# Router scores by Exp, expert 1's down product in f32r passes, and a new order on VectorE

**Profile.** How to read it: one execution, slowest core, us unless ns; L and a number is a source line. 1 busy time by engine, 2 the same in 40 slices (tenths; PEclk the granted TensorE clock), 3 DMA queues, 4 the chain that set the end, 5 groups by cost and what they waited for, 6 DMA issues and landing times.

```text
span 219.3 us, 2999 instructions
## 1 busy us (share of the span) xinstructions
PE 211.3 (96%) x878; PEld 141.8 (65%) x878; DVE 183.5 (84%) x383; ACT 174.4 (80%) x298; POOL 54.2 (25%) x48
## 2 busy tenths in 40 slices
PE   8989999999989899999999999999999999999993
PEld 8646364476756667676766767676767856675662
DVE  3797989998899968988889878989789798992684
ACT  2898797938879689996899788996799848954872
POOL 1002063222540226222260225321270225100100
PEclk9999999999999999999999999999999999999999
DMA  6990092006300265002900146002920147004701
GB/s 190 354 312 4 20 318 86 1 10 248 140 0 0 84 185 205 3 0 95 357 22 3 55 145 275 0 3 90 288 94 3 51 135 289 0 3 140 304 27 69
DMA packets 10128, 25.27 MB, mean 115 GB/s; under 512 B 1408, under 2 KB 3456, under 8 KB 9984
## 3 DMA queue, kind: packets, MB, share of 16 engines
q1 hardware_dynamic: 9680, 24.81, 32.8%
q10 hardware_dynamic: 432, 0.27, 0.5%
HBM read 22.45 MB, written 2.62 MB: 114 GB/s over the span
## 4 chain that ended last, share of the span: by engine, by line
ACT 34%; PE 20%; DVE 15%; DMA 15%; issue 10%; POOL 3%; SPq 3%; DVEq 0%; POOLq 0%; ACTq 0%
ACT L286 11%; DMA gates<-gate_dram 8%; ACT gated_hi L380 7%; DMA gate_dram<-gate_T 5%; ACT bank L367 5%; DVE h_gated L705 3%; PE bank L1097 3%; PE bank L1048 3%; PE bank L935 3%; POOL x_decay L498 3%; PE bank L937 3%; PE bank L936 3%; ACT silu L356 2%; DMA small<-in_small 2%; ACT gate_sum L319 2%
## 5 line engine op out<-in xcount | busy, mean ns | idle before, releaser
L935 PE MATMUL bank<-x_hi,w_hi 128*128 128x512 f32 x105 | 54.5, 519 | 0.3 <-DVE w_lo L807 0.3
L286 ACT ACT_TABLE_LOAD x38 | 48.8, 1283 | 1.4 <-PEq L1227 0.7
L705 DVE TENSOR_TENSOR h_gated<-bank,gates 128x512 f32<-128x512 f32 x56 | 37.3, 682 | 6.4 <-DMA gates<-gate_dram 4.0
L936 PE MATMUL bank<-x_hi,w_lo 128*128 128x512 f32 x105 | 41.1, 392 | 0.0
L937 PE MATMUL bank<-x_lo,w_hi 128*128 128x512 f32 x105 | 41.1, 391 | 0.0
L367 ACT ACTIVATE bank<-bank 128x512 f32<-128x512 f32 x56 | 32.4, 582 | 10.0 <-PE bank L937 9.3
L1048 PE MATMUL bank<-h_shared,w_down 128*128 128x512 f32 x64 | 30.2, 596 | 0.3 <-DVE h_shared L695 0.2
L1097 PE MATMUL bank<-h_gated,w_down 128*128 128x512 f32 x58 | 29.5, 596 | 0.4 <-DVE h_gated L705 0.4
L935 PEld LDWEIGHTS bank<-x_hi,w_hi 128*128 128x128 f32 x105 | 19.7, 188 | 13.8 <-issue 8.7
L936 PEld LDWEIGHTS bank<-x_hi,w_lo 128*128 128x128 f32 x105 | 19.8, 188 | 10.2 <-issue 7.4
L695 DVE SCALAR_TENSOR_TENSOR h_shared<-silu,bank 128x512 f32<-128x512 f32 x32 | 21.6, 678 | 3.7 <-ACT silu L356 3.4
(11 more groups left out here) (159 smaller groups left out, 375.3 us busy)
## 6 DMA issues: line engine op xcount, KB each, us to landing
gates<-gate_dram SPq DMA_DIRECT2D x32, 512.0 KB, 5.4
out_T<-out_sb SPq DMA_DIRECT2D x7, 256.0 KB, 2.0
x_all<-in_xT SPq DMA_DIRECT2D x1, 1280.0 KB, 9.5
u_in<-in_uD SPq DMA_DIRECT2D x8, 128.0 KB, 3.1
x_all<-in_xT SPq DMA_DIRECT2D x3, 256.0 KB, 4.2
w_raw<-in_r1T SPq DMA_DIRECT2D x1, 512.0 KB, 5.7
w_down<-in_r2T SPq DMA_DIRECT2D x1, 512.0 KB, 7.6
gate_dram<-gate_T SPq DMA_DIRECT2D x8, 64.0 KB
```

Of the source, the lines that this page charges most:

```text
L286: nc.scalar.preload_act_table_set(name)
L705: tt(h_gated[k % NH][:], UP[e][:], gates[g % 2][:, e * N:(e + 1) * N], ALU.mult).then_inc(h_gated_ready, 1)
L935: nc.tensor.matmul(out, w_hi[:, w, :], hi, start=True, stop=False)
L936: nc.tensor.matmul(out, w_lo[:, w, :], hi, start=False, stop=False)
```

**Timings so far.**

| what | value |
|---|---|
| time, median of 3 | 221.77 us (221.04 to 222.25) |
| the profiled execution's own time | 221.11 us |
| its span | 219.3 us |
| TensorE busy | 211.3 us, 96% |
| VectorE busy | 183.5 us, 84% |
| ScalarE busy | 174.4 us, 80% |
| table loads of ScalarE | 38, 48.8 us |
| TensorE busy from 115.89 to 140.89 us | 25.00 of 25.00 us |
| the same from 65.89 to 90.89 us | 23.92 of 25.00 us |
| granted TensorE clock | 1.00 in every slice |

**Reference program.**

```
# layer 2: two shared experts, eight routed ones, two chosen by the router
h = silu(x @ s_w1[e].T) * (x @ s_w3[e].T);  shared += h @ s_w2[e].T
s = sigmoid(concat(x, t) @ W_router.T)
_, topk_idx = top_k(s + router_bias, 2)
gates = s_sel / (sum(s_sel) + 1e-9)          # 1/2 each where the sum is not above 1e-9
h = gelu(x @ r_w1[e].T);  routed += h @ r_w2[e].T * gates[e]
x = x + (shared / 2 + routed) / 4
# layer 3
x = x + gelu(x @ W.T + fc_bias + (x @ v / 128) @ u.T / 16 + b)
```

**Modification.** For groups 1 to 7 the score is computed by Exp of the negated sum, with 1 + e and a reciprocal on VectorE; the Exp is in the table of the logarithms, so the separate load ahead of these is dropped. Expert 1 joins the experts whose down product is done in three f32r passes. TensorE does the up products 6 and 7 and the next group's low-rank, first shared and router products ahead of expert 1's down (ahead of expert 2's before). VectorE takes the effective weight to the head of a group, x2 ahead of the comparison, and x's low part behind the turned gates. Two small steps of the gate chain are fused, and some tiles share memory.

```diff
-MIDDLE = (2, 3, 4, 5, 6)
+MIDDLE = (1, 2, 3, 4, 5, 6)
...
+                    nc.scalar.activation(score_rows[:], ROUTE[:, 0:S], ACT.Exp, scale=-1.0, bias=minus_cond[:, g:g + 1])\
+                        .then_inc(score_rows_ready, 1)
...
                 if g >= 1 and nxt:
-                    load_table("natural_log_exp_and_others")
                     inverses(g + 1)
...
                 if nxt:
-                    load_table("sigmoid_and_others")
+                    load_table("natural_log_exp_and_others")
                     scores(g + 1)
...
+            def sigmas(g):
                 link = gate_link(g, 0)
                 dve.wait_ge(score_ready, g + 1)
+                link(nc.vector.tensor_scalar(t8["risen"][:], sc, 1.0, None, ALU.add))
+                link(nc.vector.reciprocal(t8["sigma"][:], t8["risen"][:]))
...
-                link(nc.vector.tensor_scalar(t8["chosen"][:], t8["above"][:], 2.0, None, ALU.is_lt))
-                link(tt(t8["kept"][:], t8["chosen"][:], sc, ALU.mult))
+                link(nc.vector.scalar_tensor_tensor(t8["kept"][:], t8["above"][:], 2.0, score_of(g), ALU.is_lt, ALU.mult))
...
             def start(g):
                 nxt = g + 1 < GROUPS
-                if APART < g + 2 < GROUPS:
-                    x_low(g + 2)
+                effective(g)
                 turn_scores(g)
+                sigmas(g)
+                residual2(g - 1)
                 compare(g)
-                effective(g)
                 count(g)
-                residual2(g - 1)
                 shared(g, 0)
                 divisors(g)
                 shared(g, 1)
                 chosen_gates(g)
                 gates_out(g)
-                if g + 2 == APART:
-                    x_low(APART)
+                if APART <= g + 2 < GROUPS:
+                    x_low(g + 2)
...
                 expert(g, 7)
                 gated_low(g, 4)
+                gated_low(g, 5)
...
-                    if e == 2 and g >= 1:
+                    if e == 1 and g >= 1:
+                        up(g, 6)
                         up(g, 7)
                         if nxt:
                             lowrank(g + 1)
                             shared_up(g + 1, 0)
                             route(g + 1)
                     expert_down(g, e)
-                    if e + 5 < (E if g == 0 else E - 1):
+                    if e + 5 < (E if g == 0 else E - 2):
                         up(g, e + 5)
```

More of the change, by code:

```diff
@@ L35 @@
 SMALL = INDEX + 2
-GATE_STEPS = 13
-KEPT_STEP = 6
+FIRST_STEPS = 12
+GATE_STEPS = 14
+KEPT_STEP = 7
 SETUP_STEPS = 8
@@ L87, in build @@
         route_cond = sb("route_cond", [128, GROUPS])
+        minus_cond = sb("minus_cond", [128, GROUPS])
         x_all = sb("x_all", [128, B * S])
@@ L105, in build @@
         scaled_cum = sb("scaled_cum", [128, GB * PAD])
-        hidden = sb("hidden", [128, N])
+        hidden = x_decay
         x1 = [sb(f"x1_{p}", [128, N]) for p in range(2)]
@@ L112, in build @@
         score = sb("score", [128, S])
-        t8 = {n: sb(n, [128, GB, E]) for n in ("biased", "above", "chosen", "kept", "even", "gate_a")}
+        t8 = {n: sb(n, [128, GB, E]) for n in ("risen", "sigma", "biased", "above", "kept", "even", "gate_a")}
         t1 = {n: sb(n, [128, GB]) for n in ("denom", "empty2", "divisor", "inv_denom")}
-        pairs = {n: sb(n, [128, GB, E, E]) for n in ("lead", "beaten")}
+        lead = sb("lead", [128, GB, E, E])
+        beaten = lead
         gate_cols = sb("gate_cols", [128, S])
@@ L150, in cand_of @@
         def cand_of(g):
-            return hidden if g == 2 else inp_cand
+            return x3 if g == 2 else inp_cand
         def route_bank(g):
@@ L206, in build, with steps_behind @@
         block = ctx.enter_context(nc.Block())
+        def steps_behind(g):
+            return FIRST_STEPS + GATE_STEPS * (g - 1) if g else 0
         def side(h):
@@ L339, in scores @@
                 if g == 0:
-                    act.wait_ge(route_cond_ready, 1)
+                    act.wait_ge(route_cond_ready, 2)
                 else:
                     act.wait_ge(score_ready, g)
-                nc.scalar.activation(score_rows[:], route_bank(g)[:, 0:S], ACT.Sigmoid, bias=route_cond[:, g:g + 1])\
-                    .then_inc(score_rows_ready, 1)
+                if g == 0:
+                    nc.scalar.activation(score_rows[:], FIRST_ROUTE[:, 0:S], ACT.Sigmoid, bias=route_cond[:, 0:1])\
+                        .then_inc(score_rows_ready, 1)
+                else:
+                    nc.scalar.activation(score_rows[:], ROUTE[:, 0:S], ACT.Exp, scale=-1.0, bias=minus_cond[:, g:g + 1])\
+                        .then_inc(score_rows_ready, 1)
             def split_x1(g):
@@ L482, in new_infos @@
                 else:
-                    pool.wait_ge(gate_step, GATE_STEPS * (g - 1) + KEPT_STEP)
+                    pool.wait_ge(gate_step, steps_behind(g - 1) + KEPT_STEP)
                 nc.gpsimd.tensor_tensor(new_info[:], cand_of(g)[:], inv_sum[:], ALU.mult).then_inc(new_info_ready, 1)
@@ L649, in link, with score_of, compare @@
                     if wait:
-                        dve.wait_ge(gate_step, GATE_STEPS * g + done)
+                        dve.wait_ge(gate_step, steps_behind(g) + done)
                 return link
-            def compare(g):
+            def score_of(g):
+                return t8["sigma"][:] if g else sc
+            def sigmas(g):
                 link = gate_link(g, 0)
                 dve.wait_ge(score_ready, g + 1)
+                link(nc.vector.tensor_scalar(t8["risen"][:], sc, 1.0, None, ALU.add))
+                link(nc.vector.reciprocal(t8["sigma"][:], t8["risen"][:]))
+            def compare(g):
+                link = gate_link(g, 2 if g else 0)
                 if g == 0:
+                    dve.wait_ge(score_ready, 1)
                     dve.wait_ge(consts_loaded, 16)
-                link(tt(t8["biased"][:], sc, per_expert(route_bias), ALU.add))
+                link(tt(t8["biased"][:], score_of(g), per_expert(route_bias), ALU.add))
                 others = t8["biased"][:].unsqueeze(2).to_broadcast([128, GB, E, E])
                 own = t8["biased"][:].unsqueeze(3).to_broadcast([128, GB, E, E])
-                link(tt(pairs["lead"][:], others, own, ALU.subtract))
-                link(tt(pairs["beaten"][:], pairs["lead"][:], margin.unsqueeze(1).to_broadcast([128, GB, E, E]), ALU.is_ge))
+                link(tt(lead[:], others, own, ALU.subtract))
+                link(tt(beaten[:], lead[:], margin.unsqueeze(1).to_broadcast([128, GB, E, E]), ALU.is_ge))
             def count(g):
-                link = gate_link(g, 3)
-                link(nc.vector.tensor_reduce(t8["above"][:], pairs["beaten"][:], AX.X, ALU.add))
-                link(nc.vector.tensor_scalar(t8["chosen"][:], t8["above"][:], 2.0, None, ALU.is_lt))
-                link(tt(t8["kept"][:], t8["chosen"][:], sc, ALU.mult))
+                link = gate_link(g, 5 if g else 3)
+                link(nc.vector.tensor_reduce(t8["above"][:], beaten[:], AX.X, ALU.add))
+                link(nc.vector.scalar_tensor_tensor(t8["kept"][:], t8["above"][:], 2.0, score_of(g), ALU.is_lt, ALU.mult))
             def divisors(g):
-                link = gate_link(g, 6)
+                link = gate_link(g, 7 if g else 5)
                 link(nc.vector.tensor_reduce(t1["denom"][:], t8["kept"][:], AX.X, ALU.add))
@@ L675, in divisors @@
                      wait=False)
-                link(tt(t8["even"][:], t8["chosen"][:], wide(t1["empty2"]), ALU.mult))
+                link(nc.vector.scalar_tensor_tensor(t8["even"][:], t8["above"][:], 2.0, wide(t1["empty2"]), ALU.is_lt, ALU.mult))
             def chosen_gates(g):
-                link = gate_link(g, 10)
+                link = gate_link(g, 11 if g else 9)
                 if g == 0:
@@ L686, in gates_out @@
             def gates_out(g):
-                dve.wait_ge(gate_step, GATE_STEPS * (g + 1))
+                dve.wait_ge(gate_step, steps_behind(g + 1))
                 if g >= 1:
@@ L781, in _ @@
             nc.vector.tensor_copy(route_cond[:], ROUTE[:, KEPT + B:KEPT + B + GROUPS]).then_inc(route_cond_ready, 1)
+            nc.vector.tensor_scalar(minus_cond[:], ROUTE[:, KEPT + B:KEPT + B + GROUPS], -1.0, None, ALU.mult)\
+                .then_inc(route_cond_ready, 1)
             effective(0)
@@ L946, in gate_waits @@
                 elif g == 2:
-                    pe.wait_ge((w_eff_ready, w_eff_ready, route_cond_ready)[n], 1)
+                    pe.wait_ge((w_eff_ready, w_eff_ready, route_cond_ready)[n], n // 2 + 1)
                 elif n == 0:
```

**Estimate beforehand.** TensorE alone was taken to set the pace in the middle groups. Terms: -1.1 -1.1 +1.5 +1.0 +0.8 = +1.1 us, less a little for the shorter ScalarE queue, giving 222.6 us, range 220.3 to 224.6.

**Outcome.** Change in run time: +3.0%.

The changed kernel takes 227.45 us (median of 6, 227.44 to 229.94) against 221.57 us before (median of 6, 221.04 to 222.33). The ratio is 1.030, with a 95% interval of 1.024 to 1.035: slower by about 5.9 us, and outside the predicted range. The profiled execution has a span of 227.9 us; it is one of two in six in which TensorE's clock fell for some microseconds, and these are about 2.2 us longer than the four others (spans of 225.6 to 225.7 us).

What follows compares the result with a forecast made beforehand.

Steps and rivals of the forecast that it cites:

- the table loads off the path: Middle groups: the six table loads that ScalarE drops, 1.28 us each, lie off the path, as TensorE alone sets the pace.
- the saving of the down product: Expert 1's down falls from 0.86 us to three passes of 0.70 us: 0.16 us a group, some 1.1 us over seven.
- x2 ahead of the comparison: VectorE makes x2 earlier, so the linear product's single wait of 1.1 us for x2 should vanish: -1.1 us.
- The terms for expert 1's part: Down saving -1.1 us, waits in five groups +1.5, group 1's wait for x3 +1.0, last group +0.8.
- VectorE has one low part more: Last group: one more low part, 0.6 to 0.7 us, right ahead of the last downs, and later gates: 0.8 us more.
- the earlier low-rank product: It comes 0.86 us earlier, using up slack 0.88: waits of 0.2 to 0.3 us in five groups; group 1 about 1 us.

Runs made afterwards that it cites:

- the added work alone: Kernel before plus expert 1's unused high part on ScalarE and one more low part on VectorE, shared tiles, TensorE's work and order unchanged: 225.51 us.

**Why the prediction was wrong.**

The forecast was 222.6 us, slower by about 1 us in the likeliest case; the kernel took 227.45 us. The sign was right and the size was off by more than five times.

**The main cause.** TensorE sets the pace, but in every group it stands in a loop with VectorE, and the change made this loop longer in two places (x2 and x3, which VectorE makes, are x behind the second and the third layer). The larger is expert 1's part: its down product in three passes, the low part that VectorE makes for it, and TensorE's new order. With this part taken out of the changed kernel it took 224.69 us, 2.8 us less. With this part alone added to the kernel before, it took 228.15 us, 6.6 us more, all at a lower clock; without the clock that is some 4.4 us, an estimate from the 2.2 us that the lower clock goes with in the changed kernel. The smaller is x2 ahead of the comparison: 2.6 us by itself, 1.0 us on top of the rest.

How expert 1's part does it shows best with only its high part on ScalarE and its low part on VectorE added to the kernel before, and TensorE left alone: that took 225.51 us, 4.4 us more than the 221.12 us of before, and the linear product waited for x2, 0.57 us in a middle group. VectorE's row of work up to x2 has no pause there, and x2 came 0.72 us later, the length of one low part (0.68 us). Against this TensorE saves 0.15 us in a group (0.71 us for the three-pass down in place of 0.86). Whether ScalarE's 0.61 us adds to it was not run by itself.

In the changed kernel the loop closes elsewhere, as x2 stands ahead of the comparison. A middle group takes 8.03 us from the low-rank product to the start of x2, which TensorE's last down product sets (VectorE is idle for 1.03 us ahead of it), 17.36 us of VectorE's row from x2 to x3, and 0.15 us to the next low-rank product: 25.54 us. Six three-pass downs in place of five lie in the first stretch (0.71 us), the comparison in the second. So in these groups the low part is not what x2 waits for; in the last group it counts.

**Not contradicted: the table loads off the path.** They were said to bring nothing; no run dropped them alone. Table loads fell from 48.8 to 41.1 us in sum, and ScalarE's idle time ahead of the Silu rose from 9.5 to 19.4 us, mostly waiting for TensorE. The Trainium skill, page "ScalarE activation tables: per-element evaluation and per-set limits", section "What a function is on this engine", says that functions of one set need no switch; the trace agrees, as the Exp and the logarithm of the inverses follow each other with no load between (at 121.09 and 121.36 us).

**Right: the saving of the down product.** 0.16 us a group was forecast, 0.15 us measured.

**The step that failed most: x2 ahead of the comparison, entered as a gain of 1.1 us and nothing else.** The terms for expert 1's part came to +2.2 us together, where the runs show 2.8 to some 4.4 us; the term for x2 was -1.1 us, where they show +1.0 to +2.6 us. The wait of 1.1 us did go. But x2 needs the last down product, so VectorE now stands idle ahead of it (1.03 us in a middle group), with the comparison, the gates, the shared products and the scans behind. With only x2 and the effective weight ahead in the kernel before, it took 224.11 us, 2.57 us more than its 221.54 us: a gain of 1.3 us in one group, but losses of 1.2, 1.5 and 1.0 us in group 1, in the stretch into group 7 and at the end. There the late shared products and gates met a TensorE with less other work.

**The second step that failed: "VectorE has one low part more", charged in the last group only, at 0.8 us with the late gates.** From the last low-rank product to the end 2.65 us were added. Of these the added high and low part alone bring 1.6 us and x2 ahead alone 1.0 us. The middle groups were treated as if VectorE could take its new work in: forecast to grow by about 0.1 us net, they grew by 0.55 us. The prediction looked at single slacks of TensorE (0.88 us ahead of the low-rank product) and not at VectorE's own row of work, which in the kernel before runs without a pause from the low parts to x2. Of the 0.55 us, 0.27 us are there without expert 1's part; x2 ahead alone takes 0.10 us off, so the Exp scores and the other position of x's low part stand behind some 0.37 us. Which of the two, no run shows.

**The right number, in part by luck: the earlier low-rank product.** The forecast of 0.2 to 0.3 us of wait for x3 in each middle group, and about 1 us more in group 1, met 0.29 us and 1.9 us in place of 0.7 us. But it gave TensorE's new order as the reason. With that order alone, and expert 1 in plain f32, the kernel took 224.59 us and showed a wait of 1.6 us in group 1 and none in the middle groups; there the wait came only with VectorE's later x3. What was missed besides is the clock behind group 1's wait: at full clock that kernel's span was 221.1 us, with a lower mean clock (0.992) 222.7 to 223.6 us. In the changed kernel it met two executions of six and added about 2.2 us to those.

**Why the parts do not add.** At the full clock expert 1's part costs some 4.4 us alone (the estimate above) and x2 ahead 2.6 us alone, but the whole change 5.9 us. Both make VectorE late, and a part of the lateness is paid once: with x2 put back the changed kernel took 226.47 us in its one execution at full clock, only 1.0 us less (227.90 us in the median of four), as the linear product then waited for x2 again. With expert 1's part out it took 224.69 us. That is 0.6 us more than x2 ahead alone, which leaves little in the total for the Exp scores and the other position of x's low part: what they add in the middle groups is partly won back at the ends. Neither was run alone.

**What to carry to other kernels.**

Before a job moves from the engine that sets the pace to one that is 84% busy, look at the receiving engine's unbroken row of work up to its next handover: there a job of 0.68 us counted in full (0.70 us a group when it was added alone), in each round of the loop, against 0.15 us saved. An instruction that needs the end of another engine's row should stand behind all that does not need it, and a wait that it removes must be weighed with what it holds up. A change that makes one wait of TensorE near 2 us should be priced with the clock too: behind waits of 1.7 and 1.9 us it fell to half here, behind others of 1.6 and 1.7 us it did not.

**What the runs showed of the hardware.**

TensorE's clock fell to 1.2 GHz behind a wait of 1.9 us in group 1, and behind 1.7 us in the kernel with expert 1's part alone. Behind a wait of 1.6 us the profiled execution of the kernel with TensorE's order alone kept 2.4 GHz, while three more executions of that kernel had a lower mean clock (0.992). How long the wait was in those three is not shown. The kernel with the added work alone kept 2.4 GHz behind a wait of 1.7 us of the linear product in group 1. So the length of the wait alone does not tell whether the clock falls.

A VectorE instruction on 4 columns took 0.64 us (the line at 127.84) where it took 0.17 us in the kernel before; it ends with GpSimd's product of 127.16 to 128.45, and in the last group, where GpSimd is idle, it took 0.17 us. In the changed kernel all six groups with this overlap show 0.63 to 0.65 us; with x2 put back the step no longer falls under the product and takes 0.17 us in every group, so it adds 0.47 us to the gates' way in the changed kernel. The Trainium skill, page "SBUF — State Buffer", section "Who interferes with whom", says that VectorE's tensor_scalar in some modes and GpSimd exclude each other for a whole instruction; the trace agrees.

The f32r passes of the up products started 0.230 us apart in the middle groups of the kernel before and 0.233 us apart in the changed kernel, at full clock in both. The two kernels with the Exp scores kept showed 0.232 us, the four built on the kernel before 0.229 to 0.231 us. Over the 48 such passes of a middle group this is about 0.15 us; the cause was not tried.
